# Decoder block on one core: five stages made one pipeline by tiles, GLU stages by single tiles, their second bias added by POOL

## The chip, the cores and the metric

The kernel runs on one core of a Trainium2 chip. The metric is the device time of one execution in microseconds (us); lower is better. The engines are TensorE (PE, with its weight loads as PEld), VectorE (DVE), ScalarE (ACT), GpSimd (POOL) and SyncE (SP). Each works through its own list of instructions in order; semaphores tie the lists together.

## The reference, cut to what matters

A state of 32 sequences of 64 tokens with 128 features (2048 rows) goes through twelve residual blocks, each ended by a layer norm. The change concerns the second to the fourth:

```python
x = _layernorm(x + _L0_xattn_ref(x, ctx_1024, ...))   # L0_CROSS: both directions, gated
x = _layernorm(x + _L0_ffn_ref(x, wqkv, ...))         # two layers of F attention + GLU
x = _layernorm(x + _L1_attn_ref(x, wq, ...))          # L1_ATTN: 16 heads of 64, latent keys
...
def _layer(x, wqkv, qs, ksc, wo, lg, lb, w1, b1, w2, b2):   # inside _L0_ffn_ref, twice
    h = shift_token(x)
    q, k, v = split(h @ wqkv); q, k = rotary_xpos(l2norm(q) * qs, l2norm(k) * ksc)
    x = x + local_attention(q, k, v) @ wo
    h = norm(shift_token(x)) * lg + lb
    a, g = jnp.split(h @ w1 + b1, 2, axis=-1)
    return x + (a * gelu(g)) @ w2 + b2
```

All inputs and the output are f32.

## The kernel before

The 2048 rows are 16 tiles of 128 rows (two sequences each), kept in SBUF for the whole program as `state`; `inner` holds the rows inside the two F layers. Each stage runs over all tiles before the next begins (`STEPS`, line 101). Even tiles use one set of buffers and four PSUM banks (stream 0), odd tiles the other (stream 1), so a tile's buffers are needed again two tiles later.

The order of the work is written out by hand, engine by engine. Three skeletons give it:

- `by_tile_steps` (line 279) runs the F attentions (F0_ATTN, F1_ATTN) and L1_ATTN. In step k an engine runs a fixed list of operations, each for tile k minus a fixed lag: `tile(0)` is the newest tile, `tile(4)` the one staged four steps earlier. Steps 0 to 3 fill the pipeline, four more drain it; the twelve between are a hardware loop of six rounds with two steps each.
- `piped` (line 272) runs the GLU stages (F0_GLU, F1_GLU) two tiles at a time: the back half of one pair beside the front half of the next.
- `piped3` (line 300) runs L0_CROSS, two tiles at a time in three parts.

An F tile's path is: POOL stages the tile (line 327), PE turns it (332), ACT copies it shifted (340, 342), PE projects queries and keys (313), ACT squares (925), DVE sums the squares (967), POOL raises them to the power -1/2 (828), DVE scales (975) and rotates (792 to 794), POOL adds the halves (833), PE turns the heads (763), ACT copies (929), PE scores, DVE takes the maximum and subtracts (406, 408), ACT exponentiates (416), DVE sums and normalizes (798 to 808), PE turns the probabilities (429) and mixes, ACT copies (933), PE projects the output, DVE adds it to the tile (987). The values are projected beside this (copied by ACT, 938).

A GLU tile's path is: stage, turn, shifted copy, turn back (1297), statistics on DVE (1361 to 1367), POOL's power (1269), DVE normalizes (1371), PE turns (1311), ACT scales (1336), PE's products with `w1` (called "up" here, 12 instructions on `w_fg`), ACT's Gelu (1327), DVE's gated product (1352), PE's products with `w2` ("down", 6 instructions) and a product of `ones_row` with the bias row `b2` (2 instructions), DVE's addition (363, or 366 and 369 in F1_GLU, which also ends with the layer norm, 383 to 395).

Each stage starts with a wait for all tiles of the stage before (`tile_done`). F1 and L1 begin by an activation of a one-element tile, `warm` (917, 1136), that has the Exp table loaded, the GLU stages by one for Gelu (1320). L1 also begins with 32 PE instructions that multiply two weights (`vo_made`, `vo_kept`), copied by ACT (1138), before its first tile.

L0_CROSS adds its value biases on PE: four products of `ones_row` with a bias row for each tile (`project_values`).

## Time and profile before

| | us |
|---|---|
| three runs | 1748.5, 1758.23, 1757.73; median 1757.73 |
| profiled execution | 1753.09 |
| its span, first to last instruction | 1751.1 |
| PE busy in the span | 1344.3 (77%) |
| DVE busy | 1193.8 (68%) |
| POOL busy | 772.5 (44%) |
| ACT busy | 692.5 (40%) |

The profiled execution is 1753.09 us, 2.0 us more than its span. Its mean granted TensorE clock is 0.883 of full speed. Busy shares are averages over thirteen stages that are limited in different ways. Read in order of time, the stages in question lie at: L0_CROSS 131 to 256.5 us, F0_ATTN to 418.8, F0_GLU to 490.5, F1_ATTN to 654.5, F1_GLU to 735.1, L1_ATTN to 977.

### The profile page before, as it was taken

How to read it: one execution, taken by the hardware profiler on the slowest of the kernel's cores; microseconds unless marked ns; L12 is line 12 of the kernel's file. 1: busy time of each engine (PE TensorE's matmuls, PEld its weight loads, DVE VectorE, ACT ScalarE, POOL GpSimd, SP SyncE). 2: the span in 40 equal slices, each digit the busy share in tenths (PEclk: the TensorE clock that was granted, in tenths of full speed). 3: DMA queues.
4: the chain of work that ended last, by engine and by line, in shares of the span. 5: the costliest groups of instructions: out<-in, count | busy, mean ns of one | idle time of the engine just before them, and what ended most of it. 6: DMA issues, size and time to landing. Idle time of an engine off the chain costs nothing.

```text
span 1751.1 us, 41028 instructions
## 1 busy us (share of the span) xinstructions
PE 1344.3 (77%) x15494; PEld 926.6 (53%) x15509; DVE 1193.8 (68%) x2616; ACT 692.5 (40%) x1430; POOL 772.5 (44%) x918
## 2 busy tenths in 40 slices
PE   4879978886878877789998787856888761998830
PEld 2646644665746556546665455753555561565510
DVE  4984657994459965558888485434778723898867
ACT  1542224554335543324444353332555420555520
POOL 2551117772157742235553363534556515556610
PEclk9998978998989998979999898786999965999965
DMA  8000000000000000000000000212000013000000
GB/s 315 1 1 0 0 1 1 0 0 21 0 1 1 0 6 7 19 1 1 0 0 1 1 0 25 48 41 105 0 1 0 8 33 31 1 0 1 0 3 24
DMA packets 17872, 30.54 MB, mean 17 GB/s; under 512 B 4213, under 2 KB 14069, under 8 KB 17030
## 3 DMA queue, kind: packets, MB, share of 16 engines
q1 hardware_dynamic: 15878, 25.59, 4.2%
q0 software_dynamic: 1920, 3.94, 1.6%
q8 instruction: 50, 0.82, 0.2%
q14 instruction: 24, 0.20, 0.0%
HBM read 24.54 MB, written 4.98 MB: 17 GB/s over the span
## 4 chain that ended last, share of the span: by engine, by line
PE 48%; DVE 18%; issue 15%; POOL 11%; ACT 5%; DMA 1%; SPq 0%; POOLq 0%; DVEq 0%; ACTq 0%
PE ps L313 39%; DVE maxima L406 5%; PE ps L429 4%; DVE arena L408 3%; POOL inv_norm L828 3%; PE ps L763 3%; ACT arena L416 2%; DVE heads_out L705 2%; POOL arena L833 2%; POOL arena L493 2%; DVE sq_sum L967 1%; POOL arena L1744 1%; POOL rstd L347 1%; PE ps L332 1%; POOL xs L327 1%
## 5 line engine op out<-in xcount | busy, mean ns | idle before, releaser
L313 PE MATMUL ps<-arena 64*64 64x64 f32 (+5 forms) x7937 | 381.9, 280 | 34.6 <-DVE arena L1938 7.0
L313 PEld LDWEIGHTS ps<-arena 64*64 64x64 f32 (+4 forms) x7937 | 236.7, 134 | 163.0 <-issue 117.6
L493 POOL TENSOR_TENSOR arena<-arena,w_const 128x1024 f32<-128x1024 f32 x96 | 182.3, 1901 | 153.0 <-DVE arena L690 66.6
L406 DVE TENSOR_REDUCE maxima<-ps 128x16 f32<-128x1024 f32 (+1 forms) x144 | 158.4, 1100 | 58.1 <-PE ps L313 55.7
L416 ACT ACTIVATE arena<-arena 128x1024 f32<-128x1024 f32 (+1 forms) x144 | 138.6, 962 | 130.3 <-DVE arena L408 129.7
L429 PE MATMUL ps<-w_const,arena 128*128 128x128 f32 x1024 | 143.0, 281 | 37.7 <-ACT arena L416 32.8
L408 DVE TENSOR_TENSOR arena<-ps,maxima 128x1024 f32<-128x1024 f32 (+1 forms) x144 | 159.2, 1106 | 4.9
L828 POOL TENSOR_TENSOR inv_norm<-sq_floor,minus_half 128x16 f32<-128x16 f32 x32 | 121.8, 3805 | 80.4 <-DVE sq_floor L970 80.4
L347 POOL TENSOR_TENSOR rstd<-var_eps,minus_half 128x1 f32<-128x1 f32 x144 | 78.2, 558 | 167.9 <-DVE var_eps L389 144.3
L423 ACT COPY arena<-ps 128x1024 f32<-128x1024 f32 (+1 forms) x144 | 131.3, 912 | 50.8 <-PE ps L429 50.2
L429 PEld LDWEIGHTS ps<-w_const,arena 128*128 128x128 f32 x1024 | 115.1, 144 | 61.1 <-ACT arena L416 43.1
L705 DVE RECIPROCAL heads_out<-ps 128x128 f32<-128x128 f32 x96 | 91.4, 952 | 56.4 <-PE ps L313 55.6
L313 PE MATMUL ps<-w_fa,shT 128*64 128x256 f32 (+1 forms) x384 | 108.7, 504 | 12.3 <-ACT shT L342 7.1
L332 PE MATMUL ps<-w_const,xs 128*128 128x128 f32 x192 | 63.7, 338 | 51.2 <-POOL xs L327 49.9
L645 ACT COPY arena<-ps 64x128 f32<-64x128 f32 x192 | 49.1, 256 | 114.9 <-PE ps L313 113.8
L763 PEld LDWEIGHTS ps<-w_const,arena 128*128 128x128 f32 x512 | 58.8, 146 | 61.9 <-issue 41.2
L763 PE MATMUL ps<-w_const,arena 128*128 128x128 f32 x512 | 71.3, 285 | 26.1 <-POOL arena L833 22.0
L332 PEld LDWEIGHTS ps<-w_const,xs 128*128 128x128 f32 x192 | 28.4, 148 | 109.5 <-issue 56.8
L327 POOL COPY xs<-state 128x128 f32 (+1 forms) x144 | 56.4, 393 | 57.4 <-PE ps L313 51.4
L833 POOL TENSOR_TENSOR arena<-arena 128x1024 f32<-128x1024 f32 x32 | 75.2, 2349 | 7.9 <-DVE arena L794 7.9
L313 PEld LDWEIGHTS ps<-w_fa,shT 128*64 128x64 f32 (+1 forms) x384 | 41.1, 164 | 45.7 <-issue 33.0
L1019 POOL TENSOR_TENSOR arena<-arena 128x1024 f32<-128x1024 f32 x16 | 37.9, 2372 | 61.2 <-DVE arena L794 61.2
(295 smaller groups left out, 2718.2 us busy)
## 6 DMA issues: line engine op xcount, KB each, us to landing
experts<-in_pack_moe SPq DMA_DIRECT2D x2, 4180.0 KB, 19.6
w_fa<-in_pack_fa SPq DMA_DIRECT2D x2, 1024.0 KB, 11.2
moe_in<-state SPq DMA_DIRECT2D x2, 1024.0 KB, 5.4
w_a<-in_pack_a SPq DMA_DIRECT2D x1, 1824.0 KB, 16.9
moe_out<-arena SPq DMA_DIRECT2D x5, 256.0 KB, 2.3
w_fg<-in_pack_fg SPq DMA_DIRECT2D x2, 537.0 KB, 11.8
ctxT<-in_ctxT SPq DMA_DIRECT2D x1, 1024.0 KB, 7.6
out<-state SPq DMA_DIRECT2D x1, 1024.0 KB, 5.1
```

The lines of the kernel that those rows point to most:

```text
L313: return nc.tensor.matmul(o, lhsT, rhs, start=start, stop=stop, skip_group_check=True)
L332: nc.tensor.transpose(bank(s, 0, 0, P), xs[s][:, :], ident).then_inc(signal["x_turned"], 1)
L406: nc.vector.reduce_max(mx, sc, X_AXIS).then_inc(signal["max_ready"], 1)
L408: nc.vector.tensor_tensor(probs(s)[:, 0:heads * S].rearrange("p (a h k) -> p a h k", a=2, h=half), sc, mx.unsqueeze(3).broadcast_to([P, 2, ...
L416: nc.scalar.activation(probs(s)[:, 0:n], probs(s)[:, 0:n], ACT.Exp, scale=scale)\
L423: nc.scalar.copy(probsT(s)[:, 0:n], pair(s, 2)[:, 0:n]).then_inc(signal["probsT_ready"], 1)
L429: last = nc.tensor.transpose(pair(s, 2)[:, j * P:(j + 1) * P], probs(s)[:, j * P:(j + 1) * P], ident)
L493: nc.gpsimd.tensor_tensor(keys_wide(s).rearrange("p (b h t) -> p b h t", b=SEQS, h=8), key8(s).rearrange("p (b t) -> p b t", b=SEQS).unsqu ...
L705: nc.vector.reciprocal(heads_out[s][:, :], bank(s, 1, P, 2 * P)).then_inc(signal["sums_inverted"], 1)
L763: last = nc.tensor.transpose(pair(s, first)[:, j * P:(j + 1) * P], source[:, j * P:(j + 1) * P], ident)
L828: nc.gpsimd.tensor_tensor(inv_norm[s][:, :], sq_floor[s][:, :], minus_half[:, :], ALU.pow)\
L833: nc.gpsimd.tensor_tensor(roped(s), roped(s), rope_swapped(s), ALU.add)\
```

## The change

F0_ATTN, F0_GLU, F1_ATTN, F1_GLU and L1_ATTN become one step of the program, "chain". `by_tile_steps` takes a list of stages; in the four drain steps of a stage each engine also runs the four fill steps of the next, the older stage's operations first. The wait for the whole stage before is gone; a tile's staging waits for that tile of the stage before, and `first=` waits guard the PSUM banks and buffers that the older stage's last two tiles still hold. The GLU stages become step lists like the others, one tile a step. Their bias product on PE goes: PE turns `b2` into a 128-row tile once, and POOL adds it to the residual (`residual`). The weight product of L1 and these bias tiles are made ahead of F0_ATTN. The `warm` activations are gone. In the F attentions the lags of all operations but the staging and the first turn grow by one, and the place at which the list is cut into steps moves; the L1 list on ACT is cut elsewhere too. L0_CROSS also loses its four bias products a tile: the bias is added after the mixing, by two DVE instructions where one multiplied before.

```diff
-STEPS = (("narrow", (L0_ATTN,)), ("cross0", (L0_CROSS,)), ("wide_f", (F0_ATTN,)), ("glu", (F0_GLU,)),
-         ("wide_f", (F1_ATTN,)), ("glu", (F1_GLU,)), ("wide_l1", (L1_ATTN,)), ("narrow", (L1_CROSS,)),
+STEPS = (("narrow", (L0_ATTN,)), ("cross0", (L0_CROSS,)), ("chain", (F0_ATTN, F0_GLU, F1_ATTN, F1_GLU, L1_ATTN)),
+         ("narrow", (L1_CROSS,)),
          ("moe1", (L1_MOE,)), ("narrow", (L2_ATTN, L2_CROSS)), ("moe2", (L2_MOE,)),
...
+            def wait_before(self, name, s, first=None):
+
+                if not self.early():
                     self.eng.wait_ge(signal[name], at(name, self.ph, self.v - 2, s))
+                elif first:
+                    self.wait_first(first, s)
+
+            def wait_first(self, name, s):
+
+                if self.early() and self.ph - 1 in FIRES[name]:
+                    self.eng.wait_ge(signal[name], at(name, self.ph - 1, TILES - 2 + self.v, s))
 
             def wait_phase_before(self, s):
...
-        def by_tile_steps(eng, ph, depth, step):
-
-            back = -(-depth // 2)
-
...
-            for j in range(back):
-                turns(whole(j))
-            with eng.Fori(0, TURNS - back) as turn:
-                turns(lambda k: Turn(eng, ph, turn + (back - k)))
-            for j in range(TURNS, TURNS + back):
-                turns(whole(j))
+            last_ph, last_depth, last_step = None, 0, None
+            for ph, depth, step in parts + [(None, 0, None)]:
+                back = -(-max(depth, last_depth) // 2)
+                for j in range(back):
+                    for n in STREAMS:
+                        if last_step:
+                            last_step(tiles_at(whole(last_ph, TURNS + j), n))
+                        if step:
+                            step(tiles_at(whole(ph, j), n))
+                if step:
+                    with eng.Fori(0, TURNS - back) as turn:
+                        for n in STREAMS:
+                            step(tiles_at(lambda k: Turn(eng, ph, turn + (back - k)), n))
+                last_ph, last_depth, last_step = ph, depth, step
...
                         stage(t, s)
-                    for t, s in tile(1):
+                    for t, s in tile(2):
                         inverse_norms(t, s)
-                    for t, s in tile(2):
...
                         turn_x(t, s)
                     for t, s in tile(4):
                         output(t, s)
-                    for t, s in tile(0):
-                        project(t, s)
-                    for t, s in tile(2):
-                        turn_queries(t, s)
-                    for t, s in tile(1):
-                        project_values(t, s)
-                    for t, s in tile(3):
-                        turn_probs_pe(t, 8, streams=(s,), ready="heads_normal")
-                    for t, s in tile(2):
-                        score(t, s)
-                    for t, s in tile(3):
-                        mix(t, s)
-                by_tile_steps(pe, ph, 4, step)
-            return run
+                return step
+            return steps
 
...
+                def stage(t, s):
+                    t.wait_before("x_turned", s, first="x_turned")
+                    t.wait_phase_before(s)
+                    stage_pool(t, s, inner)
+
+                def h_inverse(t, s):
+                    t.wait("h_var", s)
+                    nc.gpsimd.tensor_tensor(h_rstd[s][:, :], h_var[s][:, :], minus_half[:, 0:1], ALU.pow)\
+                        .then_inc(signal["h_rstd"], 1)
+
+                def residual(t, s):
+                    if ph == F0_GLU:
+                        t.wait_last(s)
+                        nc.gpsimd.tensor_tensor(glu_resid(s), tile_of(inner, t, s), glu_bias(ph), ALU.add)\
+                            .then_inc(signal["resid_ready"], 1)
+                        return
+                    t.wait_before("res_sum", s)
+                    nc.gpsimd.tensor_tensor(glu_resid(s), tile_of(inner, t, s), glu_bias(ph), ALU.add)\
+                        .then_inc(signal["outer_sum"], 1)
+                    t.wait("outer_sum", s)
+                    nc.gpsimd.tensor_tensor(glu_resid(s), glu_resid(s), tile_of(state, t, s), ALU.add)\
+                        .then_inc(signal["resid_ready"], 1)
+
+                def step(tile):
+                    for t, s in tile(3):
+                        residual(t, s)
+                    for t, s in tile(0):
+                        stage(t, s)
+                    for t, s in tile(1):
+                        h_inverse(t, s)
+                    if ph == F1_GLU:
+                        for t, s in tile(4):
+                            norm_pool(t, s)
+                return step
...
+                def step(tile):
+                    for t, s in tile(0):
+                        turn_x(t, s)
+                    for t, s in tile(2):
+                        up(t, s)
+                    for t, s in tile(0):
+                        turn_h(t, s)
+                    for t, s in tile(1):
+                        turn_normal_h(t, s)
+                    for t, s in tile(3):
+                        down(t, s)
+                return step
...
+                def step(tile):
+                    for t, s in tile(0):
+                        turned_x(t, s)
+                    for t, s in tile(1):
+                        normal_turned(t, s)
+                    for t, s in tile(2):
+                        gelu(t, s)
+                return step
...
+                def step(tile):
+                    for t, s in tile(1):
+                        h_norm(t, s)
+                    if ph == F1_GLU:
+                        for t, s in tile(4):
+                            sum_statistics(t, s)
+                    for t, s in tile(3):
+                        gated(t, s)
+                    for t, s in tile(0):
+                        h_statistics(t, s)
+                    if ph == F1_GLU:
+                        for t, s in tile(4):
+                            norm_tile(t, s)
+                    for t, s in tile(3):
+                        add(t, s)
...
+                pe.wait_ge(tile_done, 2 + 16 * phases[0])
+                for c in range(8):
+                    for par in range(2):
+                        rows = slice(par * S, (par + 1) * S)
+                        mm(pair(0, 0)[rows, c * D:(c + 1) * D], part("a1", "wv")[rows, c * S:(c + 1) * S],
+                           part("a1", "wo")[rows, c * D:(c + 1) * D])
+                for n, ph in enumerate(GLU):
+                    last = mm(bank(1, 0, n * D, (n + 1) * D), ones_row[:, :], part("rows", glu_pack(ph) + "_b2"))
+                last.then_inc(vo_made, 1)
...
+                    act.wait_ge(loaded[n], 16)
+                act.wait_ge(vo_made, 1)
+                nc.scalar.copy(value_out(), pair(0, 0))
+                for n, ph in enumerate(GLU):
+                    last = nc.scalar.copy(glu_bias(ph), bank(1, 0, n * D, (n + 1) * D))
+                last.then_inc(vo_kept, 1)
+                by_tile_steps(act, chain_steps(f_scalar(act), glu_scalar(act), l1_scalar(act), phases))
...
-                            mm(o, src[:, b * S:(b + 1) * S], part("x0", name), stop=False)
-                            last = mm(o, ones_row[:, 0:S], part("rows", "x0_b" + name[1:]), start=False)
+                            last = mm(o, src[:, b * S:(b + 1) * S], part("x0", name))
                     last.then_inc(signal["v_projected"], 1)
...
+                for way, name in enumerate(("x0_bv_s", "x0_bv_c")):
+                    last = mm(bank(0, 3, way * D, (way + 1) * D), ones_row[:, :], part("rows", name))
+                last.then_inc(x0_bias_made, 1)
+                pe.wait_ge(x0_bias_kept, 1)
                 piped3(pe, (ph,), body)
...
-                    nc.vector.tensor_tensor(both_mixed(s).rearrange("p (w d) -> p w d", w=2),
-                                            bank(s, 3, 0, 2 * D).rearrange("p (w d) -> p w d", w=2),
-                                            inv_sum[s][:, 0:2].unsqueeze(2).broadcast_to([P, 2, D]), ALU.mult)\
-                        .then_inc(signal["heads_normal"], 1)
+                    for way in range(2):
+                        cols = slice(way * D, (way + 1) * D)
+                        last = nc.vector.scalar_tensor_tensor(
+                            out=both_mixed(s)[:, cols], in0=bank(s, 3)[:, cols], scalar=inv_sum[s][:, way:way + 1],
+                            in1=value_biases()[:, cols], op0=ALU.mult, op1=ALU.add)
```

The order of the instructions before, on ACT, at the end of F0_ATTN and the start of F0_GLU (line 416 is Exp, 1336 the scaling ahead of the up products):

```order
L929 COPY arena<-ps 128x1024 [waits q_turned]
L423 COPY arena<-ps 128x512 [waits probs_turned]
L933 COPY arena<-ps 128x512 [waits mixed]
L416 ACTIVATE arena<-arena 128x512 [waits scores_shifted]
L423 COPY arena<-ps 128x512 [waits probs_turned]
L933 COPY arena<-ps 128x512 [waits mixed]
L1320 ACT_TABLE_LOAD
L1320 ACTIVATE warm<-warm 128x1 [waits loaded_fg0]
L340 COPY shT<-ps 64x128 [waits x_turned]
L342 COPY shT<-ps 64x2x63
L340 COPY shT<-ps 64x128 [waits x_turned]
L342 COPY shT<-ps 64x2x63
```

And now, at the same place (434 is Exp, 1368 the scaling, 1375 Gelu, 358 and 360 the shifted copy of a GLU tile):

```order
L358 COPY shT<-ps 64x128 [waits x_turned,h_turned]
L360 COPY shT<-ps 64x2x63
L1368 ACTIVATE xT<-ps,w_fg 128x128 [waits hn_turned]
L1375 ACT_TABLE_LOAD
L1375 ACTIVATE arena<-ps,w_fg 128x128 [waits up_ready]
L1375 ACTIVATE arena<-ps,w_fg 128x128
L1375 ACTIVATE arena<-ps,w_fg 85x128
L434 ACT_TABLE_LOAD
L434 ACTIVATE arena<-arena 128x512 [waits scores_shifted]
L441 COPY arena<-ps 128x512 [waits probs_turned]
L962 COPY arena<-ps 128x512 [waits mixed]
L358 COPY shT<-ps 64x128 [waits x_turned,h_turned]
```

The last tile's Exp stood ahead of all GLU work; it now stands behind the first GLU tile's Gelu, and each change of function has its table load.

The GLU loop on PE before, the first part of a round of two tiles (342 to 346 are up products):

```order
L313 MATMUL ps<-xT,w_fg 128x128 [waits hnT_ready]
L313 MATMUL ps<-xT,w_fg 128x128
L313 MATMUL ps<-xT,w_fg 85x128
L313 MATMUL ps<-xT,w_fg 128x128 x2
L313 MATMUL ps<-xT,w_fg 85x128
L251 ISA
L332 MATMUL ps<-w_const,xs 128x128 [waits x_staged]
```

And now, one step of that loop (1312 and 1317 turn the tile back and turn the normalized tile; the last two rows are the down products):

```order
L331 MATMUL ps<-xT,w_fg 128x128 [waits hnT_ready]
L331 MATMUL ps<-xT,w_fg 128x128
L331 MATMUL ps<-xT,w_fg 85x128
L331 MATMUL ps<-xT,w_fg 128x128 x2
L331 MATMUL ps<-xT,w_fg 85x128
L1312 MATMUL ps<-w_const,shT 128x128 [waits xT_ready]
L252 REGISTER_ALU
L1317 MATMUL ps<-w_const,heads_out 128x128 [waits h_normal]
L283 ISA
L252 REGISTER_ALU [waits tile_done]
L331 MATMUL ps<-w_fg,arena 128x128 [waits gated_ready]
L331 MATMUL ps<-w_fg,arena 128x128 x2
```

A step now holds one tile's up products and another's down products, with the bias product gone from between them.

The head of the F1_ATTN loop on ACT, now (358 is the shifted copy, 954 the squares):

```order
L313 UNCONDITIONAL_BRANCH
L313 ISA
L252 REGISTER_ALU [waits v_projected]
L358 ACT_TABLE_LOAD
L358 COPY shT<-ps 64x128 [waits x_turned]
L360 COPY shT<-ps 64x2x63
L252 ISA
L434 ACTIVATE arena<-arena 128x512 [waits scores_shifted]
L252 REGISTER_ALU
L954 ACTIVATE arena<-ps 128x1024 [waits q_projected]
```

Before, the loop held no table load; `warm` had it done ahead of the loop. Now the load stands inside, once a round.

## Rows read from the trace of the kernel before

**Rows 1.** windows view: F0 attention, GLU0, GLU1; us, busy per engine, clock

```profile
256.00:418.00 162.00, 134.49 (x1583) 89.34 (x1584) 127.46 (x192) 77.19 (x130) 103.06 (x49) 0.92 0.00 1
...
418.80:490.50 71.70, 57.51 (x368) 48.21 (x368) 30.83 (x128) 28.65 (x98) 12.39 (x32) 0.89 0.05 12
...
654.60:735.00 80.40, 58.39 (x368) 48.30 (x368) 47.72 (x208) 29.23 (x98) 21.24 (x48) 0.90 0.02 7
```

**Rows 2.** the chain of waits, F0 attention to F1; start, us

```profile
328.80 1.22 DVE sq_sum L967
...
346.41 1.22 DVE sq_sum L967
...
449.51 1.60 PE ps L313 x12
...
457.44 1.59 PE ps L313 x12
...
496.62 1.23 DVE sq_sum L967
```

**Rows 3.** PE in order of time, one turn of GLU0; start, us, operation

```profile
451.06 1.49 PE L313 MATMUL ps<-xT,w_fg 128*128 128x128 f32 x12
...
454.09 0.85 PE L313 MATMUL ps<-w_fg,arena 128*128 128x128 f32 x6
454.87 0.48 PE L313 MATMUL ps<-w_rows,ones_row 1*128 1x128 f32 x2
...
456.56 0.49 PE L1311 MATMUL ps<-w_const,heads_out 128*128 128x128 f32 x2
```

**Rows 4.** DVE in order of time, the same turn of GLU0

```profile
453.49 0.86 DVE L1352 SCALAR_TENSOR_TENSOR arena<-ps,w_fg,arena 128x128 f32<-128x128 f32 x3 [0.58 <-ACT arena L1327]
...
455.75 0.93 DVE L1371 TENSOR_SCALAR heads_out<-ps,h_moments,h_rstd 128x128 f32<-128x128 f32 x2 [0.52 <-POOL h_rstd L1269]
```

**Rows 5.** PE in order of time, a bias product of L0_CROSS

```profile
201.78 0.43 PE L313 MATMUL ps<-w_rows,ones_row 1*64 1x128 f32 x2
```

**Rows 6.** DVE in order of time, one turn of L0_CROSS

```profile
201.59 0.35 DVE L1594 TENSOR_SCALAR gate<-gate 128x128 f32<-128x128 f32 x2
...
207.13 0.42 DVE L1554 TENSOR_TENSOR arena<-ps,inv_sum 128x256 f32<-128x256 f32 x1
```

**Rows 7.** PE in order of time, start of the L1 attention

```profile
735.24 3.31 PE L313 MATMUL ps<-w_a 64*64 64x128 f32 x32 [3.04 <-DVE state L395]
739.65 0.33 PE L332 MATMUL ps<-w_const,xs 128*128 128x128 f32 x1 [1.10 <-ACT arena L1138]
```

**Rows 8.** DVE in order of time, end of F0 attention, start of GLU0

```profile
410.41 0.29 DVE L987 TENSOR_TENSOR inner<-state,ps 128x128 f32<-128x128 f32 x1 [1.32 <-PE ps L313]
...
418.49 0.29 DVE L987 TENSOR_TENSOR inner<-state,ps 128x128 f32<-128x128 f32 x1 [6.24 <-PE ps L313]
...
432.81 0.28 DVE L363 TENSOR_TENSOR inner<-inner,ps 128x128 f32 x1
```

**Rows 9.** ACT in order of time, end of F0 attention, start of GLU0

```profile
409.12 0.63 ACT L416 ACTIVATE arena<-arena 128x512 f32<-128x512 f32 x1
...
416.35 1.28 ACT L1320 ACT_TABLE_LOAD   x1
417.64 0.20 ACT L1320 ACTIVATE warm<-warm 128x1 f32<-128x1 f32 x1
...
427.17 0.87 ACT L1327 ACTIVATE arena<-ps,w_fg 128x128 f32<-128x128 f32 x3 [2.50 <-PE ps L313]
```

**Rows 10.** POOL in order of time, the first staging copies of F1

```profile
490.60 0.53 POOL L327 COPY xs<-inner 128x128 f32<-128x128 f32 x2 [7.74 <-DVE inner L363]
```

**Rows 11.** ACT in order of time, F0 attention in its steady state

```profile
324.07 0.59 ACT L938 COPY arena<-ps 128x512 f32<-128x512 f32 x1
```

**Rows 12.** DVE in order of time, first key rotation of the L1 attention

```profile
749.96 1.22 DVE L792 TENSOR_TENSOR arena<-ps,w_const 128x1024 f32<-128x1024 f32 x1 [2.83 <-PE ps L313]
...
751.70 0.68 DVE L794 TENSOR_TENSOR arena<-ps,w_const 128x512 f32<-128x512 f32 x1
```

More of the change, by code:

```diff
@@ L1130, in step, with steps, turned_x @@
                         output(t, s)
-                by_tile_steps(pe, ph, 4, step)
-            return run
+                return step
+            return steps
         def l1_scalar(act):
-            def run(ph):
-                nc.scalar.activation(warm[:, :], warm[:, :], ACT.Exp)
-                act.wait_ge(vo_made, 1)
-                nc.scalar.copy(value_out(), pair(0, 0)).then_inc(vo_kept, 1)
+            def steps(ph):
+                def turned_x(t, s):
+                    t.wait_first("up_ready", s)
+                    turn_x_act(t, s, shifted=False)
                 def latent(t, s):
```

450 lines of the change are left out of this document (233 added, 217 removed).

## The prediction

> **What bounds the kernel now.** I read first the windows by stage, which give each engine's busy time in a stage; the reader is to see there that no engine fills any of the three stages shown [rows 1]. F0 attention: PE 134 and DVE 127 of 162 us. GLU0: PE 58 and DVE 31 of 72. GLU1: PE 58 and DVE 48 of 80. Second, the chain of waits, to see what a stage's pace is made of. In the F attentions the chain comes back to the same DVE line (the sum of squares) every 17.6 us, two tiles, so 8.8 us a tile; in GLU0 it goes from one group of up products to the next pair's in 7.93 us, so 3.97 a tile [rows 2]. Third, PE and DVE in order of time in GLU0. Both tiles of a pair go through the same engine one behind the other, and then the next engine gets them: DVE stands 0.58 us for ACT's Gelu and 0.52 us for POOL's power, PE stands while they work [rows 3, 4]. So the GLU stages are bound by the hand-overs of a pair, the F attentions by a chain through DVE, POOL and PE.
>
> What the change can win is therefore in three places: the pace of the GLU steps, the ends and beginnings of stages, and PE's bias products.
>
> **The change part by part.** I work against the profiled execution, 1753.09 us. The median of the three runs, 1757.73, is 4.6 above it, so the forecast may lie up to that much over the sum.
>
> *L0_CROSS.* Four bias products of 0.43 us (starting 0.36 apart) go from each tile [rows 5]: 1.4 us a tile, 2.9 a turn of two tiles, 23 in all. In the first two turns nothing but PE is behind, and 2 x 2.9 is won. In the other six DVE runs for 5.5 us from the gate's first step to the next heads [rows 6] beside just those products, and PE would wait there; DVE also gets two instructions where it had one, some 0.2 us more a tile. I take 0.4 a turn. Sum -8.2; the ends are 0 and -23. The bias tile made at the start costs nothing while POOL clears its buffers there; uncovered it would be about 1 us.
>
> *The preparation* (32 products, ACT's copy, now also the two bias tiles) stood ahead of L1: 735.24 to 739.65, 4.4 us [rows 7]. It goes there and comes ahead of F0 with about 0.9 more: +5.3. PE still waits for all of L0_CROSS first, so nothing hides it.
>
> *F steady state.* On PE, ACT and DVE the lists are cut at another place, but the cyclic order is the same, and the lags move together; POOL alone stages a tile earlier. I expect 8.8 us a tile as before, 0.
>
> *F0 into GLU0.* Before, the last two F tiles are added at 410.41 and 418.49, and the first GLU pair at 432.81 and 433.0 [rows 8]. Now GLU work fills the F drain, but ACT's order turns against it. The Exp of tile 14 stands behind the scaling of GLU tile 0, which waits for POOL and PE: I find tile 14's addition 3.5 us later, at 413.9. Then come GLU tile 0's up products (1.5), turns (0.5), ACT's scaling of the next tile (0.5), a table load (1.28), its Gelu (0.87), another load (1.28), and only then the Exp of tile 15, which ran at 409.12 before [rows 9]: now at 420 to 421. From that Exp to the addition there were 9.4 us, of which some 2 were waiting; 7.4 remain, so 428 for tile 15. GLU tile 1 follows after up products, scaling, a load, Gelu, gating and down products, 8.5 us later: 436.5 against 433.0. This seam costs +3.5 where one would hope for a gain. Ends: -6 (nothing of GLU delays F) and +8.
>
> *GLU0's pace.* Per tile PE has 1.49 (up), 0.85 (down) and three turns of 0.15 to 0.25, without the 0.48 of the bias [rows 3]: 3.0 us. DVE has 30.83/16 = 1.9, ACT 1.8, POOL 0.8 [rows 1] and now one addition of a tile more, which lies beside PE's work. A tile's steps are spread over four steps, so each engine finds its input made in the step before; I traced the hand-overs and find 0.1 to 0.7 us of slack at each. So 3.0 a step, with ends at 2.7 and the present 3.97. From tile 1's addition to the first F1 staging there are eleven steps, 33 us, against 490.60 - 433.0 = 57.6 [rows 10]: -24.6. F1's first sum of squares came 6.0 us after that staging [rows 2]; now two GLU tiles' up products and Gelu stand ahead of its projection, and I get 9.5: +3.5. Together -21.1.
>
> *F1's loop.* `warm` is gone, and at the loop's head the table may be Gelu's or Exp's, so a load stands in the loop: six of 1.28 [rows 9]. It lies between ACT's copy of the values and the shifted copy, which follow each other without a gap now [rows 11], and PE's next projection waits for just that. The chain passes through DVE, which reaches the squares about as late, so not all of it counts. Ends 0 and 7.7; I take 0.75 each, +4.5.
>
> *F1 into GLU1, and its pace.* The seam is like the first: 18.0 us from tile 15's old time to GLU tile 1 (436.5 - 418.5). GLU1 has more on DVE: 47.72/16 = 3.0 [rows 1], and in each step DVE must wait for POOL's power (0.52 [rows 4]) and for its own three-part statistics: 3.7 a step, ends 3.0 and 4.7. 18.0 + 11 x 3.7 = 58.7 to L1's first staging, against 80.4 plus the 0.5 before it [rows 1]: -22.2.
>
> *GLU1 into L1.* The preparation goes, -4.4, but L1's first turn stands behind that step's GLU work, +3.4. The gated products of GLU tiles 14 and 15 stand in DVE's list behind L1's key rotation of the step before, which takes 749.96 to 752.38 = 2.4 [rows 12], and PE's list stands still for the down products behind them: 2.4 + 0.86 + 0.85 = 4.1, twice: +8.2. Together +7.2, ends 0 and +12.
>
> Sum: -8.2 + 5.3 + 3.5 - 21.1 + 4.5 - 22.2 + 7.2 = -31.0; 1753.1 - 31.0 = 1722.1. With the median's offset in part I forecast 1724.
>
> Table loads: the trace shows 1.28 us, with the next activation right behind it at 417.64 and no gap ahead [rows 9]. The Trainium skill's page "ScalarE: Activation LUTs" (What ACT_TABLE_LOAD costs) adds a drain of about 1.38 us to each switch, and its rules say to do all work of one set before switching, which speaks against this change. By that figure nine loads more than before would add 12 us, for 1734; this trace does not show such a drain.
>
> **The rivals.**
>
> *The GLU steps come no faster* (20%). For it: the hand-overs are as many as before, and POOL gets work into the ring. Against it: a pair's waits [rows 4] are just what one-tile steps with lags take away. With 3.97 and 4.7 a step, 11 x 0.97 and 11 x 1.0 are lost again: 1722 + 21.7 = 1744, no change by a measurement.
>
> *The seams cost nothing* (10%). If ACT gets through the first Gelus before the last Exp is due, tile 15 is not delayed by 9.5 us at either seam: 1722 - 19 = 1703. Against it stands ACT's order, where Exp of tile 15 comes after that Gelu in any case.
>
> *A step is a chain through all engines* (8%), the slower end. If in each GLU step the turn, statistics and power (about 1.3), normalization (0.93/2 [rows 4]), turn, scaling (about as long), up (1.49), Gelu (0.87), gating (0.86) and down (0.85) come out one behind the other, say because a guard for the two-deep buffers closes the ring within a step, a step takes some 6.5 us: 11 x 3.5 and 11 x 2.8 more, 1722 + 69 = 1791. It decides against the change from about 5.2 and 5.9 a step on. For it: only two sets of buffers. Against it: each guard waits for something two steps back.
>
> *A load waits for ACT to run empty* (4%): the work in flight ahead of a load is at most a copy of 0.59 [rows 11], nine loads more than before, 5 us: 1727. It would be hard to tell from the forecast.
>
> **How the numbers follow.** The forecast has 58%. Its own range is 1705 to 1740: 0.3 us a step up or down at 22 steps (7), the loop's loads (4), L0_CROSS (6), the seams (8). The range for eight in ten reaches to the first two rivals and a little beyond: 1700 to 1750. A measurement of this kernel can tell about 1% (17.6 us) from no change; the bound is 1740. Faster: nearly all of the forecast, the seams and the loads, 0.71. Within 1%: the first rival and some of the forecast's tail, 0.21. Slower: 0.08.
>
> **What would show it.** In the changed profile GLU0's up products come every 3.0 us and GLU1's every 3.7, PE over 85% busy in GLU0; F tiles every 8.8. At both F-to-GLU seams ACT shows Gelu, load, Exp, load in a row and tile 15's addition some 14 us behind tile 14's, where it was 8.1. F1's loop has six loads and is some 5 us longer than F0's. L0_CROSS is 8 us shorter. The forecast is wrong if the GLU steps take 4 us or more, if F's own pace moves from 8.8, or if POOL's addition stands in the chain of waits.

## The result and the profile after

The changed kernel takes 1728.14 us in the median (1725.3 to 1731.0), the kernel before on the same chip 1757.63: ratio 0.984, with a 95% interval of 0.983 to 0.986. That is 1.6% less. The forecast was 1724, in a range of 1700 to 1750. In a second set of runs the ratio was 0.981 (0.977 to 0.984). Single times scatter: on one chip the kernel before took 1745.1 to 1745.8 us four times, at a mean granted clock of 0.889 to 0.891, and 1757.2 to 1760.5 three times, at 0.880 to 0.883.

The profiled execution of the changed kernel has a span of 1727.4 us, that of before 1751.1: 23.7 less, where the sum had 31.0. To see where they differ I cut both spans at instructions that both kernels have. "Tile 12" is the addition of an F attention's tile 12 (counted from 0), "GLU tile 1" the addition of that tile; a staging is POOL's first copy of a tile (`xs`) in a stage.

| from ... to | before | after | change | predicted |
|---|---|---|---|---|
| L0_CROSS staging ... F0 staging | 125.3 | 117.2 | -8.1 | -8.2 |
| ... F0's first shifted copy (preparation) | 0.9 | 6.8 | +5.9 | +5.3 |
| ... F0 tile 12 | 138.5 | 137.8 | -0.7 | 0 |
| ... GLU0 tile 1 (seam) | 37.0 | 43.4 | +6.4 | +3.5 |
| ... F1 tile 0 (GLU0's pace, F1's fill) | 93.1 | 66.8 | -26.3 | -21.1 |
| ... F1 tile 12 (the loop with loads) | 105.7 | 113.3 | +7.6 | +4.5 |
| ... L1 staging (seam, GLU1's pace) | 103.4 | 86.7 | -16.7 | -22.2 |
| ... L1_CROSS staging | 242.8 | 251.3 | +8.5 | +7.2 |
| all else | 904.3 | 904.0 | -0.3 | 0 |

The windows of the changed kernel that answer to [rows 1]: F0 attention, GLU0 with its seam, a stretch of GLU0 in its steady state, then GLU1 with its seam and a stretch of GLU1 (us; busy time and instruction count of PE, PEld, DVE, ACT, POOL; PE's granted clock as a share of full speed; DMA).

```profile
249.70:387.70 138.00, 116.33 (x1302) 75.86 (x1302) 109.25 (x161) 65.69 (x114) 94.97 (x45) 0.92 0.00 0
387.70:467.90 80.20, 63.02 (x616) 53.63 (x616) 47.49 (x147) 40.31 (x109) 27.31 (x50) 0.87 0.04 12
...
440.00:464.00 24.00, 22.96 (x186) 20.69 (x184) 17.77 (x70) 14.35 (x54) 11.14 (x27) 1.00 0.00 0
...
611.20:704.60 93.40, 68.84 (x625) 57.43 (x624) 60.85 (x201) 41.58 (x111) 40.53 (x78) 0.87 0.02 7
...
668.00:697.00 29.00, 23.25 (x170) 19.61 (x169) 24.11 (x96) 13.90 (x48) 17.32 (x40) 1.00 0.00 0
```

In GLU0's steady stretch PE is busy for 22.96 of 24 us: the step, 2.73 us (from one Gelu to the next), is PE's work. In GLU1 the step is 3.63 us and no engine is full: PE 23 and DVE 24 of 29. There the step closes as a ring through POOL and DVE. POOL in order of time, with the instruction that ended its wait in brackets, and then DVE:

```profile
689.82 0.55 POOL L365 TENSOR_TENSOR rstd<-var_eps,minus_half 128x1 f32<-128x1 f32 x1 [1.33 <-DVE var_eps L829]
690.33 0.45 POOL L1283 TENSOR_TENSOR gate<-inner,outT 128x128 f32<-128x128 f32 x1
690.95 0.46 POOL L1286 TENSOR_TENSOR gate<-gate,state 128x128 f32<-128x128 f32 x1 [0.16 <-POOL gate L1283]
691.35 0.29 POOL L345 COPY xs<-inner 128x128 f32 x1
691.60 0.55 POOL L1273 TENSOR_TENSOR h_rstd<-h_var,minus_half 128x1 f32<-128x1 f32 x1
693.41 0.55 POOL L365 TENSOR_TENSOR rstd<-var_eps,minus_half 128x1 f32<-128x1 f32 x1 [1.27 <-DVE var_eps L829]
```

```profile
692.25 0.41 DVE L1406 TENSOR_SCALAR heads_out<-ps,h_moments,h_rstd 128x128 f32<-128x128 f32 x1 [0.30 <-POOL h_rstd L1273]
692.58 0.28 DVE L825 BATCH_NORM_STATS2 stats<-total 128x6 f32<-128x128 f32 x1
692.97 0.18 DVE L827 BATCH_NORM_AGGREGATE moments<-stats 128x2 f32<-128x6 f32 x1
693.18 0.15 DVE L829 TENSOR_SCALAR var_eps<-moments 128x1 f32<-128x1 f32 x1
693.37 0.86 DVE L1414 SCALAR_TENSOR_TENSOR arena<-ps,w_fg,arena 128x128 f32<-128x128 f32 x3
...
695.32 0.29 DVE L1427 TENSOR_TENSOR total<-gate,ps 128x128 f32<-128x128 f32 x1
695.91 0.41 DVE L1406 TENSOR_SCALAR heads_out<-ps,h_moments,h_rstd 128x128 f32<-128x128 f32 x1 [0.30 <-POOL h_rstd L1273]
```

From one `rstd` (689.82) POOL goes through the two residual additions (690.33, 690.95), the staging copy and `h_rstd` (691.60) without a wait for another engine; DVE waits 0.30 us for that, normalizes (692.25) and takes the other statistics (692.58 to 693.18), and only then has POOL its next `rstd`, at 693.41: 3.6 us around. Those 0.30 us are DVE's only wait for another engine in a step (the next is at 695.91); the other 3.3 us are its own list, 3.0 of them busy. So POOL's path is longer than DVE's list by no more than 0.3 us. The POOL additions do stand on the path here, which the prediction had named as a sign against itself; the pace came as forecast all the same (3.63 for 3.7).

The seam from F0 to GLU0: ACT, DVE and PE in order of time.

```profile
406.52 0.62 ACT L434 ACTIVATE arena<-arena 128x512 f32<-128x512 f32 x1
...
416.73 0.46 ACT L1368 ACTIVATE xT<-ps,w_fg 128x128 f32<-128x128 f32 x1 [1.50 <-PE ps L1317]
417.21 1.28 ACT L1375 ACT_TABLE_LOAD   x1
418.50 0.87 ACT L1375 ACTIVATE arena<-ps,w_fg 128x128 f32<-128x128 f32 x3
419.40 1.28 ACT L434 ACT_TABLE_LOAD   x1
420.69 0.63 ACT L434 ACTIVATE arena<-arena 128x512 f32<-128x512 f32 x1
```

```profile
414.54 0.29 DVE L1015 TENSOR_TENSOR inner<-state,ps 128x128 f32<-128x128 f32 x1 [1.57 <-PE ps L331]
...
429.70 0.29 DVE L1015 TENSOR_TENSOR inner<-state,ps 128x128 f32<-128x128 f32 x1 [6.70 <-PE ps L331]
```

```profile
413.34 1.16 PE L331 MATMUL ps<-w_fa,arena 128*128 128x128 f32 x8 [0.68 <-ACT arena L962]
...
423.06 1.12 PE L447 MATMUL ps<-w_const,arena 128*128 128x128 f32 x4 [6.36 <-DVE arena L841]
...
427.59 2.08 PE L331 MATMUL ps<-w_fa,arena 128*128 128x128 f32 x8 [0.68 <-ACT arena L962]
...
430.04 2.71 PE L331 MATMUL ps<-xT,w_fg 128*128 128x128 f32 x12 [0.17 <-DVE inner L1015]
```

The order is the one foreseen: scaling (416.73), load, Gelu of GLU tile 0 (418.50), load, and only then the Exp of F tile 15 (420.69; tile 14's ran at 406.52). Tile 15 is added 15.2 us behind tile 14, where it was 8.1 [rows 8]. What was not foreseen is in PE's rows: the same eight output products take 1.16 us for tile 14 and 2.08 for tile 15.

```profile
421.00:424.00 3.00, 0.94 (x4) 0.71 (x4) 1.58 (x3) 0.32 (x1) 0.00 (x0) 0.50 0.00 0
424.00:430.00 6.00, 4.43 (x42) 3.70 (x41) 0.30 (x2) 1.21 (x3) 0.00 (x0) 0.50 0.00 0
```

PE stood for 6.36 us ahead of tile 15's turns (423.06), for probabilities that wait for that Exp; and from 421 to 430 its granted clock was 0.50, the lower of its two levels (windows). The last products of F0 ran at half speed, and so, in the main, did the up products of GLU tile 1 (2.71 us at 430.04, where tile 0's, shortly before the wait, took 1.60).

### The profile page after: what moved, and what is told of

Its sections match the earlier page's. It is cut to its first block, busy times and chain, and to the rows that moved or that the text cites. A ratio compares the mean times of both kernels' runs of the same rounds, so it can differ in the third digit from the quotient of the medians.

```text
span 1727.4 us, 41055 instructions
## 1 busy us (share of the span) xinstructions
PE 1291.3 (75%) x15310; PEld 903.7 (52%) x15325; DVE 1200.2 (69%) x2616; ACT 705.3 (41%) x1437; POOL 793.7 (46%) x966
## 4 chain that ended last, share of the span: by engine, by line
PE 43%; issue 20%; DVE 18%; POOL 12%; ACT 5%; DMA 1%; POOLq 1%; SPq 1%; DVEq 0%; ACTq 0%
PE ps L331 34%; DVE maxima L424 5%; PE ps L447 4%; DVE arena L426 3%; PE ps L781 3%; ACT arena L434 2%; POOL inv_norm L861 2%; POOL arena L866 2%; POOL arena L511 2%; DVE heads_out L723 2%; DVE sq_sum L995 1%; POOL rstd L365 1%; POOL arena L1868 1%; DVE arena L1414 1%; DMA arena<-moe_out,arena 1%
## 5 line engine op out<-in xcount | busy, mean ns | idle before, releaser
L331 PE MATMUL ps<-arena 64*64 64x64 f32 (+5 forms) x7937 | 384.0, 280 | 33.2 <-DVE arena L2062 7.0
L331 PEld LDWEIGHTS ps<-arena 64*64 64x64 f32 (+4 forms) x7937 | 240.2, 134 | 159.5 <-issue 117.4
L434 ACT ACTIVATE arena<-arena 128x1024 f32<-128x1024 f32 (+1 forms) x144 | 138.5, 962 | 124.9 <-DVE arena L426 124.0
L441 ACT COPY arena<-ps 128x1024 f32<-128x1024 f32 (+1 forms) x144 | 131.4, 913 | 53.8 <-PE ps L447 53.4
L331 PE MATMUL ps<-w_fa,shT 128*64 128x256 f32 (+1 forms) x384 | 107.4, 503 | 16.4 <-ACT shT L360 12.1
L331 PEld LDWEIGHTS ps<-w_fa,shT 128*64 128x64 f32 (+1 forms) x384 | 40.9, 164 | 49.3 <-issue 30.3
```

What stands on the lines that cost most here:

```text
L331: return nc.tensor.matmul(o, lhsT, rhs, start=start, stop=stop, skip_group_check=True)
L434: nc.scalar.activation(probs(s)[:, 0:n], probs(s)[:, 0:n], ACT.Exp, scale=scale)\
L441: nc.scalar.copy(probsT(s)[:, 0:n], pair(s, 2)[:, 0:n]).then_inc(signal["probsT_ready"], 1)
```

## The experiments

Runs that were timed together share a chip. Because the kernel before scatters by itself (above), many ratios are too wide to tell two variants apart, so I read the pieces from the profiles too, cut as in the table. The edits are shown shortened.

An edit is not all that moves a piece. Pieces whose instructions no edit touched differ from profile to profile, and with them the granted clock: F1's fill (staging to first addition) takes 36.5 to 39.4 us (clock 0.95 to 0.83), F1's tiles 0 to 12 with the loads 109.1 to 115.0 (1.00 to 0.96), the seam from F1 to GLU1 43.2 to 46.2, and GLU1's tile 1 to L1_CROSS's staging 290.1 to 293.3. A difference of that size at one of these places is not shown to be an edit's effect.

### One Exp ahead of F1's loop

```diff
+if ph == F1_ATTN:
+    nc.scalar.activation(warm[:, :], warm[:, :], ACT.Exp)
 with eng.Fori(0, TURNS - back) as turn:
```

> One Exp of one element on ACT just ahead of F1's loop. Theory: F1's 9.43 us a tile against F0's 8.73 is the load at the head of each of the six turns, and nearly all of it counts: the six loads go, F1's tiles come every 8.8 us, 7 us less, 1721. Rival one, the prediction's own half-way value: 4.5 us less, 1723.6. Rival two: the loads lie in ACT's idle time and F1 is longer for another reason: 1728, tiles still at 9.4.

Measured: 1721.45 us, ratio 0.983 (0.978 to 0.989), too wide to tell it from the changed kernel. In the profile F1's tiles 0 to 12 take 105.1 us for 113.3, 8.2 less, and six table loads become one ahead of the loop. The rows show what a load holds up: ACT in the loop of the changed kernel, then the same place with the Exp.

```profile
549.37 0.59 ACT L967 COPY arena<-ps 128x512 f32<-128x512 f32 x1
549.98 1.28 ACT L358 ACT_TABLE_LOAD   x1
551.27 0.26 ACT L358 COPY shT<-ps 64x128 f32<-64x128 f32 x1
```

```profile
550.27 0.59 ACT L969 COPY arena<-ps 128x512 f32<-128x512 f32 x1
550.75 0.27 ACT L360 COPY shT<-ps 64x128 f32<-64x128 f32 x1
```

The load stands between the values copy and the shifted copy, which otherwise follow each other without a gap, and PE's projection waits for that copy. PE in the changed kernel, the projection in two turns of that loop:

```profile
533.30 1.98 PE L331 MATMUL ps<-w_fa,shT 128*128 128x512 f32 x4 [1.17 <-ACT shT L360]
...
551.86 3.66 PE L331 MATMUL ps<-w_fa,shT 128*128 128x512 f32 x4 [1.17 <-ACT shT L360]
```

PE waits the same 1.17 us for the copy both times, and then takes 1.98 us for the four products or 3.66. From tile 0 on F1's turns of two tiles take 18.6, 18.6, 20.2, 20.2, 18.5 and 17.3 us, without loads 17.5 on average; the first of the six loads lies ahead of tile 0's addition, so five of these turns hold one. The wait itself costs 1.0 a turn, and where the clock falls behind it (0.92 over the turn), 1.7 more. Ten profiles have this loop with its loads, and in each five such waits of 1.17 us: 14 of the 50 are followed by products that take 3.3 to 3.7 us, none to three in a profile. The four profiles without the loads have no such wait and no such turn, and take 105.1 to 105.7 us. Three profiles with loads kept a clock of 1.00 throughout and take 109.1 to 110.1: 4.0 to 5.0 for the waits, around the prediction's 4.5. The number that the theory forecast came, but its reason, that each load counts in full, is only half of it; the other half is PE's clock.

### ACT's order at the seams from F to GLU

```diff
 def step(tile):
+    while held: held.pop(0)()
 ...
-        normal_turned(t, s)      # GLU tile 1
+        held.append(...)
 ...
-        gelu(t, s)               # GLU tile 0
+        held.append(...)
```

> On ACT alone, at both seams from an F attention to its GLU, the scaling of GLU tile 1 and Gelu of GLU tile 0 go behind the last step of F. Theory: tile 15's Exp is held up by that scaling, a load, Gelu and a second load; without them it runs some 5.5 us earlier, tile 15 is added about 9.5 us behind tile 14 instead of 15.2, and GLU tile 1's Gelu comes 6 us earlier; twice that, 12 us less, 1716, and four table loads fewer. Rival: ACT's order only hides another wait (PE's up products of GLU tile 1 wait for tile 15 in any case, and GLU tile 0 is now later): at most 3 us less, 1725 or more.

Measured: 1711.2 us, ratio 0.978 (0.973 to 0.984). Tile 12 to GLU tile 1 falls from 43.4 to 38.6 us at the first seam and from 45.1 to 38.4 at the second, 11.5 together, with four loads fewer; the theory's 12. ACT now runs Exp of tile 15 at 413.26, straight behind the shifted copy:

```profile
412.98 0.26 ACT L360 COPY shT<-ps 64x126 f32<-64x126 f32 x1
413.26 0.63 ACT L434 ACTIVATE arena<-arena 128x512 f32<-128x512 f32 x1
...
423.16 0.87 ACT L1375 ACTIVATE arena<-ps,w_fg 128x128 f32<-128x128 f32 x3
```

So ACT's order is what made these seams slow. Both gains are clear of the scatter: in the profiles that leave these seams and what surrounds them alone the first takes 43.0 to 43.4 us, the second 43.2 to 46.2. Part was given back in this profile by a longer F1 (fill 39.4 for 36.7, tiles 0 to 12 114.6 for 113.3, both at a lower clock). And 7.8 us of this run's time have nothing to do with the edit: the stages ahead of L0_CROSS and behind L1 ("all else") take 896.2 us here and 904.0 in the changed kernel.

### The order at the seam from GLU1 to L1

```diff
-for n in STREAMS:
-    last_step(... n)
-    step(... n)
+for n in STREAMS: last_step(... n)     # at L1 alone
+for n in STREAMS: step(... n)
```

> On every engine, at the seam from GLU1 to L1, both tiles' steps of the GLU drain of a turn stand ahead of both tiles' steps of L1's first turns. Theory: GLU tile 15 is held up behind L1 tile 0's query and key work on PE and DVE; L1's first staging comes 3.6 us later, but its fifth 5 us earlier, 1723. Rival: L1's first tiles are a chain of their own that sets the time, so a later start is simply later: 3.6 us more, 1732.

Measured: 1724.75 us, ratio 0.986 (0.980 to 0.992), which tells nothing beside the changed kernel. In the profile L1's first staging comes 3.1 us later and the stage behind it is 6.1 us shorter: 3.0 net. In the changed kernel PE and DVE show the hold-up:

```profile
711.69 3.23 PE L331 MATMUL ps<-w_a,shT 64*128 64x512 f32 x4 [2.51 <-DVE arena L812]
714.85 2.93 PE L331 MATMUL ps<-xT,w_fg 128*128 128x128 f32 x12
```

```profile
714.96 1.23 DVE L810 TENSOR_TENSOR arena<-ps,w_const 128x1024 f32<-128x1024 f32 x1 [3.33 <-PE ps L331]
...
717.98 0.86 DVE L1414 SCALAR_TENSOR_TENSOR arena<-ps,w_fg,arena 128x128 f32<-128x128 f32 x3
```

GLU tile 15's up products (714.85, L331 on `w_fg`) stand behind L1 tile 0's key products (711.69), which waited 2.51 us for DVE, and its gating (717.98) behind the key rotation (714.96). The hold-up is there, but the 3 us are not shown to be its price: from GLU1's tile 1 to L1_CROSS's staging this run takes 290.0 us and the changed kernel 292.9, but two runs that leave this order as it was (ACT's order at the F seams, above, and L0_CROSS as before with no bias tile, below) take 290.2 and 290.1.

### All five stages apart

```diff
-by_tile_steps(pe, chain_steps(..., phases))     # and on ACT, DVE, POOL
+for ph in phases:
+    by_tile_steps(pe, chain_steps(..., (ph,)))
```

> The five stages one after another on every engine, each drained before the next is filled; GLU steps still by single tiles. Theory: the whole gain is the pace of the GLU steps and the merged seams are worth nothing together (F into GLU loses 5 us at each seam by merging, GLU0 into F1 wins 5, GLU1 into L1 loses 3): 1720, between 1712 and 1732, with paces 2.7 and 3.6 us in the GLU stages as in the changed kernel. Rival: a good part of the gain is that fills and drains lie over each other, three GLU steps or a load of F steps at each of four seams: 1755 or more.

Measured: 1714.12 us, ratio 0.980 (0.974 to 0.985). From F0's first staging to L1_CROSS's first staging it takes 693.0 us, against 706.2 in one pipeline: 13.2 us less, with the same paces (2.73 and 3.63). Both seams from F to GLU gain 3.7 (39.6 and 41.4 us), GLU1 into L1 gains 3.7 (staging 9.6 later, stage 13.3 shorter), GLU0 into F1 loses 2.0, and F1's tiles 0 to 12 gain 4.2, all of it clock (1.00 for 0.97; the loads are still there). That last part is not the cut's doing, since merged kernels have it too (110.1 us at 1.00 in the two runs with other GLU steps, below). Of the rest, the gain at the first seam is clear of the scatter; the second F seam and GLU1 into L1 come out 1.8 and 0.9 us under the shortest that no edit touched. The times agree: this kernel took 1713.4 to 1715.6 us, and the two timed with it that stay merged, with only the Exp or L1's order changed, 1719.7 to 1727.6 (the one with ACT's order changed, 1710.0 to 1712.8, has its 7.8 us from elsewhere). The theory holds: the stages gain by what is done in the steps, and the seams as merged here cost time.

### Bias products back on PE in the GLU stages

```diff
-..., start=(n == 0), stop=(n == 2))
+..., start=(n == 0), stop=False)
+mm(bank(s, 3, 0, P), ones_row, part("rows", w + "_b2"), start=False)
```

> The GLU down products get their bias from PE again (one product with the row of ones behind the three), POOL's addition stays, with a tile of zeros. Theory: GLU0's step of 2.7 us is PE's own work, so 0.43 us more a product makes it 3.1 to 3.2; GLU1's step of 3.63 is DVE's and its hand-overs, and stays within 0.1. Together 7 us more than the changed kernel, 1735. Rival one: steps are bound by hand-overs between engines, PE has room: no change. Rival two: PE sets both: 13 us more, 1741.

Measured: ratio 0.990 (0.988 to 0.993). GLU0's step goes from 2.73 to 3.12, GLU1's from 3.63 to 3.85 (3.68 and 4.0 in turn), and F0's staging to L1_CROSS's takes 10.7 us more. Over sixteen tiles a stage the two steps give 6.2 and 3.5, so this lies between the theory's 7 and the second rival's 13. GLU0 is bound by PE, as expected. GLU1's step grows by half as much, 0.22: PE's down products now end too late for DVE's addition, which waits for them in every step:

```profile
691.14 0.29 DVE L1428 TENSOR_TENSOR total<-gate,ps 128x128 f32<-128x128 f32 x1 [0.41 <-PE ps L331]
```

So in GLU1 three ways through the step are of nearly the same length: DVE's list, POOL's, and gating, down products and addition.

### L0_CROSS's products back, without and with the bias tile

```diff
-last = mm(o, src[...], part("x0", name))
+mm(o, src[...], part("x0", name), stop=False)
+last = mm(o, ones_row[:, 0:S], part("rows", "x0_b" + name[1:]), start=False)
```

and the normalized heads by one DVE multiplication again.

> L0_CROSS alone goes back: its value bias from PE's four products a tile, one DVE instruction for the normalized heads. The preparation of the bias tile stays. Theory: L0_CROSS is 8 us longer (from its first staging to F0's first staging 125 instead of 117 us), the rest as in the changed kernel: 1736. Rival: the changed kernel's L0_CROSS is shorter only by what the new order around it gives: 0 to 3 us more.

Measured: ratio 0.991 (0.989 to 0.994). L0_CROSS takes 130.0 us: 12.8 more than in the changed kernel, and 4.7 more than in the profile of before. I suspected the making of the bias tile, and took it away too:

> L0_CROSS goes back whole: bias products on PE, one DVE instruction, and no preparation of a bias tile. Putting back the products alone made L0_CROSS 130.1 us, 4.8 longer than before the change. Theory: the bias tile's making (PE waits for ACT's copy and then starts its first products at the lower clock) costs these 4.8 us, which the prediction had at nothing: here 125 us and the kernel 8 us over the changed one. Rival: PE's clock in that stage differs between kernels for another reason: 130 us again.

Measured: ratio 0.989 (0.986 to 0.993); L0_CROSS 130.4 us. The rival holds: the making of the bias tile costs nothing that can be seen. This stage has now just the instructions of the kernel before, and differs from it in the clock. Windows of L0_CROSS, its first 25 us and the rest: before, then this run, then the changed kernel.

```profile
131.20:156.00 24.80, 24.02 (x143) 15.80 (x144) 5.66 (x16) 4.60 (x15) 2.36 (x10) 0.74 0.00 1
156.00:256.00 100.00, 88.56 (x594) 61.13 (x594) 64.90 (x239) 28.82 (x99) 14.26 (x38) 0.88 0.00 0
```

```profile
132.60:157.00 24.40, 23.66 (x118) 15.54 (x119) 5.12 (x14) 4.06 (x14) 1.80 (x9) 0.59 0.00 1
157.00:262.90 105.90, 94.89 (x620) 64.92 (x618) 66.01 (x243) 29.37 (x99) 14.95 (x40) 0.85 0.00 0
```

```profile
132.50:157.00 24.50, 19.86 (x187) 16.72 (x186) 13.28 (x46) 9.38 (x31) 3.98 (x15) 0.85 0.00 1
157.00:249.70 92.70, 59.09 (x424) 46.84 (x424) 60.30 (x227) 24.32 (x82) 12.44 (x34) 0.78 0.00 0
```

PE is busy throughout the first 25 us with the products; at a clock of 0.59 for 0.74 it gets less far (118 instructions for 143). Without the products it gets through 187. From this run to the changed kernel, the first three turns win 14.5 us (to the staging of tile 6: 24.6 for 39.1 us), and the four turns after them lose 1.8 (55.6 for 53.8). Part of the 14.5 is clock: against the profile of before, which takes 36.1 us to that staging at a clock of 0.74 at first, it is 11.4. So the products cost where PE runs alone in the fill, and nothing in the steady state.

### Three cuts and the Exp; the preparation hidden; all together

The pipeline cut at F0/GLU0, F1/GLU1 and GLU1/L1, kept from GLU0 to F1:

```diff
+for group in ((F0_ATTN,), (F0_GLU, F1_ATTN), (F1_GLU,), (L1_ATTN,)):
+    by_tile_steps(act, chain_steps(..., group), load_exp)
```

> The pipeline is cut at three of its four seams (F0 to GLU0, F1 to GLU1, GLU1 to L1) and kept from GLU0 to F1, and one Exp of one element stands ahead of F1's loop. Theory: in the run with all seams cut, F0's first staging to L1_CROSS's first staging fell from 706.2 to 693.0 us; the kept seam wins 2 us more and the loop's loads 8, so 683, and the kernel 23 us under the changed one, 1705. Rival: part of what the cuts won is the same time as the loads (tile 15's lateness through ACT), so they don't add up: 690 or more, 1712.

Measured: 1705.84 us, ratio 0.971 (0.968 to 0.973); F0's staging to L1_CROSS's 682.2 us, the expected 683. It beats both kernels. The sum came, its terms did not. Beside the run with all seams cut, the loads gave 4.0 and not 8, as the loop there already ran at a clock of 1.00; the kept seam gave the expected 2.1; and 4.8 came at F1 into GLU1 and GLU1 into L1, where both runs have the same instructions and L1's first four tiles ran at a clock of 0.81 for 0.72. Its last Exp of F0 and the next load on ACT:

```profile
409.72 0.59 ACT L964 COPY arena<-ps 128x512 f32<-128x512 f32 x1 [1.35 <-PE ps L333]
410.27 0.63 ACT L436 ACTIVATE arena<-arena 128x512 f32<-128x512 f32 x1
...
427.41 1.28 ACT L1377 ACT_TABLE_LOAD   x1
428.71 0.88 ACT L1377 ACTIVATE arena<-ps,w_fg 128x128 f32<-128x128 f32 x3
```

The preparation alone, moved behind the projection of F0's tile 1 (ACT's copies behind the first values copy, PE waiting for them only ahead of its first query turn):

```diff
-prepare(); pe.wait_ge(vo_kept, 1)      # ahead of F0
 def project(t, s):
     ...
+    if first tile 1 of F0: prepare()
```

> In the changed kernel the preparation (32 products, two bias rows, ACT's three copies) moves from ahead of F0 into F0's third step, where PE waits for the first keys; it uses banks that F's first tiles don't need yet. Theory: PE, ACT and the buffers are free there, so the preparation's 5.9 us between F0's first staging and its first shifted copy go and F0's tiles stay at their pace: 5.5 us less, 1722.5. Rival: the fill of F0 is a chain in which PE and ACT are late already, and the same work there delays tile 1 by as much: within 1 us of the changed kernel.

Measured: ratio 0.983 (0.980 to 0.985), which can't be told from the changed kernel's. The first shifted copy comes 1.0 us after the staging, 5.8 earlier; F0's tiles to tile 12 and the seam give back 1.2 each, so 3.5 are left of it at F1's staging. Between theory and rival: ACT's copies hold up tile 2's shifted copy.

Cuts, Exp and hidden preparation together:

> The pipeline cut at three seams, the Exp ahead of F1's loop, and the preparation in F0's third step. Theory: the three are in different stretches and add up: from the run with cuts and Exp (0.9707 of before) another 3.5 us, 0.969 of before, 1702. Rival: F0's fill and its cut seam share time with the preparation: 0.971, no gain on the cuts alone.

Measured: 1704.94 us, ratio 0.971 (0.968 to 0.974): no better than the cuts and the Exp, the rival's number. The 5.8 us are there at the start, but up to GLU1's tile 1 both take 396.2 us. The fill of F0 and the seam, which the rival names, give back only 1.8; GLU1's seam gives back 1.1 and F1's fill 2.8, both within the scatter of untouched pieces. In that fill PE stands for the same 3.33 us in both, and then runs the same products at different speeds; the run with cuts, then the run with all:

```profile
475.20 0.91 PE L333 MATMUL ps<-w_fg,arena 128*128 128x128 f32 x6 [3.33 <-DVE arena L1416]
```

```profile
470.74 1.62 PE L333 MATMUL ps<-w_fg,arena 128*128 128x128 f32 x6 [3.33 <-DVE arena L1436]
```

### A longer DVE instruction in the GLU steps, and the changed kernel again

```diff
-nc.vector.tensor_scalar(h_var[s][:, :], h_moments[s][:, 1:2], EPS, None, ALU.add)
+nc.vector.tensor_scalar(h_var[s][:, :], h_moments[s][:, 1:2].broadcast_to([P, 192]), EPS, ...)
```

> In both GLU stages DVE's addition ahead of the power writes 192 columns instead of one (only the first is used): some 0.2 us more of DVE a step, nothing else. Theory: GLU1's step is DVE's, so it goes from 3.63 to 3.8 or more; GLU0's is PE's and stays within 0.05 of 2.72. Rival: GLU1's step is a ring of hand-overs through DVE, POOL and PE that GLU0 has as well: both steps grow by about as much.

Measured, in one profile: the instruction takes 0.26 us for 0.15, so 0.11 more and not 0.2. GLU0's step goes to 2.78, GLU1's to 3.65. This does not decide between theory and rival in GLU1, because DVE's list got no longer: the instruction behind takes 0.33 us for 0.42 or 0.44, and from the gating to the addition DVE needs 2.2 us in both kernels. What the rows above show stands: a ring through POOL and DVE, and no more than 0.3 us of waiting for POOL in it. Another order on POOL that breaks it was not tried.

> The changed kernel itself, on the chip of the following runs: 0.983 to 0.986 of the kernel before.

Measured: 0.981 (0.977 to 0.984), 1726.71 us. From L0_CROSS to L1_CROSS its pieces are those of the first profile within 1.5 us.

## Why the prediction came out as it did

*The middle and the sign hold, the terms less well.* The sum was -31.0; the two profiles differ by -23.7 and the medians by -29.5. The gap between the last two may come from the profile of before, whose L0_CROSS is 5 us shorter than that of the same instructions in a later run (125.3 and 130.4); there is one profile of before, so this is argued, not shown. That the median came within 5 us of the forecast is in part luck: single terms are off by 5.2 (GLU0, better) to 5.5 (GLU1 with its seam, worse), and they cancel in part.

*L0_CROSS, -8.2:* the change between the profiles is -8.1, but this agreement says little. Against the later run with the same instructions it is -13. And the split was wrong: the sum gave 2.9 to each of the first two turns and 0.4 to each other; measured are 14.5 in the first three (11.4 against the profile of before) and a loss in the steady turns.

*The preparation, +5.3:* measured 5.9. That nothing hides it where it stands is shown by the run that hid it.

*F's steady pace, 0:* -0.7 over thirteen tiles.

*The seams from F to GLU:* order and lateness of tile 15 as foreseen, the price mis-sized. Tile 12 to GLU tile 1 is 6.4 longer instead of 3.5 at F0, and at F1 45.1 us where the sum had 40.5. The working counted each wait at PE's full speed; PE stood for ACT and then ran at 0.50. In two rows of the first seam that makes 2.0 us: 2.08 for 1.16 in the output products, 2.71 for 1.60 in the up products.

*GLU0's pace:* 2.73 a step instead of 3.0, at the lower end given, since PE's instructions lie closer than their added durations; F1's fill cost 1.2 (staging to first addition 36.7 for 35.5) and not 3.5, but up to 3.9 in other profiles, at a lower clock. -26.3 for -21.1.

*F1's loop, +4.5:* 7.6, or 8.2 by the run without loads. The waits are worth 4.0 to 5.0 where the clock stays up; what was left out is the clock that falls behind some of them, two of five here.

*GLU1:* the pace holds, 3.63 for 3.7, and so does most of its reason: DVE is busy for 3.0 a step, waits 0.30 for POOL's power and loses 0.3 between its own instructions. Not seen was why POOL's power comes late: the two residual additions stand ahead of it. The term as a whole, -22.2, came out at -16.7 by the seam.

*GLU1 into L1, +7.2:* 8.5, with the named place in the rows. What that order costs stays open: changing it gave 3.0 and cutting the seam 3.7 and 7.0, where the piece moves by 3.1 with no edit.

*The rivals:* "no faster" is refuted by the paces, the serial step with it. "The seams cost nothing" gave 1703, and the rows refute it for this kernel: tile 15 comes 15.2 us behind tile 14. A kernel whose seams are cut and whose loop has no loads runs at 1705. "A load waits for ACT to run empty" is not seen: the next load starts right behind the activation ahead of it. The Trainium skill's page "ScalarE: Activation LUTs" (What ACT_TABLE_LOAD costs) states a drain of about 1.38 us at every switch to a different set. The trace does not agree with that figure: the scaling ends at 417.19 (416.73 + 0.46), the load starts at 417.21, and Gelu at 418.50, 1.29 later; no drain of 1.38 us is seen. What a load costs is decided by who waits behind it.

## What to carry to other kernels

Split the pace of the steps from the ends of the stages before you pay for a pipeline: here the five stages gained by single-tile steps and by the bias products that left PE (10.7 us go back with these), and merging them lost time, 3.7 us clearly at the first seam, because two stages' orders on one engine held up the last tiles of the first. With ACT's order put right the merged seams from F to GLU took 38.6 and 38.4 us, and the cut ones 39.6 and 41.4. Where a loop can be entered with another activation table than the one that it ends with, put one activation of the loop's own function ahead of it. Price a wait of PE with what PE runs next, as its clock may be halved there.

## What was not expected of the hardware

PE's clock after a wait is not settled by the wait. In F1's loop the same products behind the same 1.17 us of waiting took 1.98 or 3.66 us, the longer in 14 of 50 cases. Two kernels with the same instructions and the same 3.33 us of idle PE ahead of them ran six products in 0.91 and 1.62 us, and the whole fill took 36.6 and 39.4. What decides between the levels stays open here. So a saving ahead of such a place can be lost again to a slower clock, as 2.8 us were in the run that also hides the preparation; whether the saving brought the slower clock about is not shown.

L0_CROSS with the same instructions had a mean granted clock of 0.85 in the profile of before and of 0.80 in a later run, 5 us apart.
